# Normalised rows in four buffers, and stacking transfers split by heads

**Trace summary.** One profiled execution on the slowest core, in us unless ns is written; L12 is line 12 of the kernel. 1 busy time (PEld: TensorE's weight loads), 2 busy tenths in 40 slices (PEclk: granted clock), 3 DMA queues, 4 the chain that ended last, 5 costly groups with the idle time before them and its releaser, 6 DMA issues. The chain is left out here.

```text
span 3317.5 us, 33475 instructions
## 1 busy us (share of the span) xinstructions
PE 2682.7 (81%) x10168; PEld 1332.2 (40%) x10168; DVE 2057.7 (62%) x2761; ACT 1275.5 (38%) x2148; POOL 1228.3 (37%) x725
## 2 busy tenths in 40 slices
PE   5788888988259999947787888888888663899994
PEld 3233343433235555523333343433343232455552
DVE  2677777776332222215989889898989974222224
ACT  1354444455122222225545454555545423222221
POOL 2112222211225555502534444443434642455552
PEclk7799999899669999968999999999999896899997
DMA  4433123330441111120000000000000005311114
GB/s 86 55 46 46 33 39 46 46 45 14 178 164 45 43 44 45 40 85 19 0 19 7 19 7 19 25 0 25 1 7 7 0 18 214 141 44 45 45 43 170
DMA packets 95709, 163.90 MB, mean 49 GB/s; under 512 B 14804, under 2 KB 64852, under 8 KB 93396
## 3 DMA queue, kind: packets, MB, share of 16 engines
q1 hardware_dynamic: 67320, 111.74, 14.0%
q0 software_dynamic: 13632, 37.24, 3.6%
q10 hardware_dynamic: 14592, 12.85, 1.2%
HBM read 96.78 MB, written 39.58 MB: 41 GB/s over the span
## 5 line engine op out<-in xcount | busy, mean ns | idle before, releaser
L863 POOL TENSOR_TENSOR mamba_drive<-mamba_dtx,mamba_b_bc 128x1280 f32<-128x1280 f32 x128 | 461.1, 3602 | 681.5 <-ACT mamba_b_bc L953 656.4
L989 DVE TENSOR_TENSOR_SCAN mamba_state<-mamba_decay,mamba_drive 128x2048 f32<-128x2048 f32 x128 | 574.9, 4492 | 71.2 <-POOL mamba_drive L863 39.1
L1674 PE MATMUL moe_h<-moe_w_all,moe_xs_t 128*128 x1136 | 538.1, 597 | 0.0
L1176 PE MATMUL mamba_ya<-mamba_state,mamba_ident 128*128 128x512 f32 x1024 | 483.1, 616 | 0.9 <-PEq L63 0.9
L450 DVE TENSOR_REDUCE att_negmax<-att_ring 128x1 f32<-128x512 f32 x512 | 346.3, 687 | 159.7 <-PE att_ring L578 147.6
L398 ACT ACTIVATE att_probs<-att_st 128x512 f32<-128x512 f32 x512 | 288.4, 598 | 245.9 <-PE att_st L603 126.6
L945 ACT ACTIVATE mamba_decay<-mamba_padded,mamba_a_neg 128x511 f32<-128x511 f32 x512 | 327.4, 712 | 142.6 <-DVE mamba_state L989 142.1
L1604 POOL TENSOR_TENSOR moe_hid<-moe_up,moe_sil 128x512 f32<-128x512 f32 x142 | 179.1, 1261 | 343.0 <-issue 314.6
L1176 PEld LDWEIGHTS mamba_ya<-mamba_state,mamba_ident 128*128 128x128 f32 x1024 | 202.8, 198 | 233.2 <-issue 226.0
L995 DVE TENSOR_TENSOR mamba_state<-mamba_state,mamba_cb 128x2048 f32<-128x2048 f32 x128 | 289.5, 2262 | 10.0 <-PE mamba_cb L1103 10.0
L1691 PE MATMUL moe_opx<-moe_w_all,moe_hid_t 128*128 x1136 | 282.2, 391 | 1.5 <-ACT moe_hid_t L1624 1.5
(11 more groups left out here) (238 smaller groups left out, 3696.7 us busy)
## 6 DMA issues: line engine op xcount, KB each, us to landing
moe_w_all<-in_w_all SPq DMA_DIRECT2D x16, 1536.0 KB, 18.6
att_q<-att_part SPq DMA_DIRECT2D x48, 256.0 KB, 8.8
att_k<-att_part SPq DMA_DIRECT2D x48, 256.0 KB, 8.0
moe_b_all<-in_b_all SPq DMA_DIRECT2D x16, 640.0 KB, 20.7
moe_x_rows<-x_rows SPq DMA_DIRECT2D x8, 1024.0 KB, 9.4
normed_rows<-moe_w_all ACTq DMA_DIRECT2D x8, 1024.0 KB, 14.2
mamba_expert_rows<-pair_rows SPq DMA_DIRECT2D x16, 512.0 KB, 4.4
moe_pair<-pair_rows SPq DMA_DIRECT2D x8, 1024.0 KB, 14.1
```

Source lines behind the costliest of these rows:

```text
L863: nc.gpsimd.tensor_tensor(drive[:, m % 2, :, 0:TP], source["dtx"][:, :, 0:TP], over_blocks(b_bc[:, m % 2, :], TP), ALU.mult).then_inc(t["d ...
L989: nc.vector.tensor_tensor_scan(flat(state[:, n % NSLOT, :, :]), flat(decay[:, n % 2, :, :]), flat(drive[:, n % 2, :, :]), 0.0, ALU.mult, A ...
L1176: last = nc.tensor.matmul(ya_banks[i], ident[:, :], state[:, n % NSLOT, i, :], start=False, stop=end_group)
L1674: last = nc.tensor.matmul(out[:, i % 2, :], xs_t[:, i % 2, c, :], w_all[:, bass.ds(e * WE + at + c * HID, HID)], start=(c == 0), stop=(c = ...
```

**Starting point.**

| | before |
|---|---|
| median of 3 runs | 3317.69 us (3316.79 to 3320.9) |
| profiled execution | 3319.26 us, span 3317.5 us |
| TensorE matmul busy | 2682.7 us (81%) |
| VectorE busy | 2057.7 us (62%) |
| ScalarE busy | 1275.5 us (38%) |
| GpSimd busy | 1228.3 us (37%) |
| stacking transfers (q and k) | 96 of 256 KB, median 8.8 and 8.0 us from issue to landing |
| stores of normalised rows | 8 of 1024 KB, median 14.2 us from issue to landing |
| expert weight loads | 16 of 1536 KB, median 18.6 us |

**Reference program.**

```python
h = layernorm(x) + positional_encoding          # attention, 16 heads of 16
q, k, v = (h @ W + b).reshape(b, s, 16, 16)     # for each of Wq, Wk, Wv
scores = einsum('bshd,bthd->bhst', q, k) / sqrt(16)
attn = softmax(scores)                          # then @ v, @ Wo
...
xt = layernorm(x).reshape(-1, 256)              # experts: 4096 tokens, 8 experts, top 2
logits = xt @ gate_w.T + gate_b
top_v, top_i = top_k(logits, 2)
h0, h1 = xt @ w0[e].T + b0[e], xt @ w1[e].T + b1[e]
out = (h0 * silu(h1)) @ w2[e].T + b2[e]         # for the two chosen experts, weighted
```

**Patch.** The stacking transfers are split in two by heads (0 to 7, 8 to 15), each half with its own semaphore. All twelve transfers of the first half are issued before those of the second. The first score waits for the first half; the end of the block waits for the second. The columns of Wq, Wk and their biases are laid out so that each chunk of 128 holds eight whole heads in order. In the expert stage the normalised rows get four buffers, one a group, and the waits for a buffer to come free go. The gate's result, which had stood behind them, gets its own tensor.

```diff
--- before.py
+++ after.py
@@ -248,7 +248,7 @@
         t = semaphores(nc, ctx, ["x_loaded", "x_stored", "dve_step", "var_ready", "rstd_ready", "x0b_ready", "out_base_ready",
                                  "hb_taken", "x1b_taken", "normed_y", "x2_base", "renewed", "norm_ready", "x1_ready", "out_ready", "h_ready",
                                  "tr_done", "xt_ready", "tok_done", "tok_used", "qk_done", "qk_in", "hi_ready", "mid_ready", "lo_ready",
-                                 "stacked", "ring_done", "ring_used", "nm_ready", *(f"nm_placed{g}" for g in range(NG)),
+                                 "stacked0", "stacked1", "ring_done", "ring_used", "nm_ready", *(f"nm_placed{g}" for g in range(NG)),
                                  "st_done", "probs_ready", "pv_done", "ot_ready"], after=setup)
         nm_placed = [t["nm_placed0"], t["nm_placed1"], t["nm_placed2"], t["nm_placed3"]]
 
@@ -310,17 +310,21 @@
                     if prologue:
 
                         ready, each = (t["hi_ready"], t["mid_ready"], t["lo_ready"]), (1, 1, DC)
-                        for part in range(3):
-                            for which, (piece, stack) in enumerate(((q_piece, other["q"]), (k_piece, other["k"]))):
-                                sp.wait_ge(ready[part], each[part] * (which + 1))
-                                for i in range(NPIECE):
-                                    if piece[i] == part:
-                                        sp.dma_start(stack[DH * i:DH * i + DH, :, :],
-                                                     parts[part][:, DC * which:DC * which + DC, :]).then_inc(t["stacked"], 16)
+                        for c in range(DC):
+                            heads = slice(c * (H // DC), (c + 1) * (H // DC))
+                            for part in range(3):
+                                for which, (piece, stack) in enumerate(((q_piece, other["q"]), (k_piece, other["k"]))):
+                                    if c == 0:
+                                        sp.wait_ge(ready[part], each[part] * (which + 1))
+                                    for i in range(NPIECE):
+                                        if piece[i] == part:
+                                            sp.dma_start(stack[DH * i:DH * i + DH, heads, :],
+                                                         parts[part][:, DC * which + c, :]).then_inc(t[f"stacked{c}"], 16)
                     if epilogue:
                         sp.wait_ge(t["out_ready"], 2)
                         sp.dma_start(token_major(x_out_d[bass.ds(last_row, S), :]), out[:, :, :]).then_inc(t["x_stored"], 16)
                     if prologue:
+                        sp.wait_ge(t["stacked1"], 16 * 2 * NPIECE)
                         sp.wait_ge(nm_placed[0], 32)
                     if epilogue:
                         sp.wait_ge(t["x_stored"], 16)
@@ -573,7 +577,7 @@
                         n = (u + LEAD) % UNITS
                         hh, q = n // TT, n % TT
                         if n == 0:
-                            pe.wait_ge(t["stacked"], 16 * 2 * NPIECE)
+                            pe.wait_ge(t["stacked0"], 16 * 2 * NPIECE)
                         ring_free(("scores", u))
                         nc.tensor.matmul(bank(("scores", u)), source["q"][0:96, hh, q * P:(q + 1) * P], source["k"][0:96, hh, :],
                                          start=True, stop=True).then_inc(t["ring_done"], 1)
@@ -1285,10 +1289,10 @@
     vareps, negmean, rstd, shift = [sb(n, [P, NGROUP, GT], F32) for n in ("ln_vareps", "ln_negmean", "ln_rstd", "ln_shift")]
     neghalf = sb("ln_neghalf", [P, GT], F32)
     late = w_all[:, (E // 2) * WE:E * WE]
-    n_normed, n_x_t = 2 * GT * D, QUAD * DC * S
-    normed = late[:, 0:n_normed].rearrange("p (k q d) -> p k q d", k=2, q=GT)
+    n_normed, n_x_t = NT * D, QUAD * DC * S
+    normed = late[:, 0:n_normed].rearrange("p (k q d) -> p k q d", k=NGROUP, q=GT)
     x_t = late[:, n_normed:n_normed + n_x_t].rearrange("p (s c n) -> p s c n", s=QUAD, c=DC)
-    l_t = late[:, n_normed + n_x_t:n_normed + n_x_t + 2 * S].rearrange("p (h n) -> p h n", h=2)
+    l_t = sb("l_t", [P, 2, S], F32)
     logit, mark_rank, is_first, is_second = [sb(n, [P, NT, E], F32) for n in ("logit", "mark_rank", "is_first", "is_second")]
     chosen = sb("chosen", [P, NT, E], BF16)
     top, second, best, exp_d, den = [sb(n, [P, NT], F32) for n in ("top", "second", "best", "exp_d", "den")]
@@ -1348,16 +1352,12 @@
             nc.gpsimd.memset(one_row[:, :], 1.0).then_inc(t["pool_filled"], 1)
             pool.wait_ge(t["pool_filled"], 3)
             for g in range(NGROUP):
-                k = g % 2
                 pool.wait_ge(t["var_ready"], g + 1)
                 nc.gpsimd.tensor_tensor(rstd[:, g, :], vareps[:, g, :], neghalf[:, :], ALU.pow).then_inc(t["rstd_ready"], 1)
                 pool.wait_ge(t["rstd_ready"], 2 * g + 1)
                 nc.gpsimd.tensor_tensor(shift[:, g, :], negmean[:, g, :], rstd[:, g, :], ALU.mult).then_inc(t["rstd_ready"], 1)
-                if g >= 2:
-                    pool.wait_ge(rows_stored[g - 2], 16)
-                    pool.wait_ge(t["tr_done"], 2 * DC * (g - 1))
                 for q in BY_POOL:
-                    nc.gpsimd.tensor_scalar(normed[:, k, q, :], x_rows[:, g * GT + q, :], mv[:, g, q, 0:1], rstd[:, g, q:q + 1],
+                    nc.gpsimd.tensor_scalar(normed[:, g, q, :], x_rows[:, g * GT + q, :], mv[:, g, q, 0:1], rstd[:, g, q:q + 1],
                                             ALU.subtract, ALU.mult).then_inc(t["pool_normed"], 1)
 
         @block.scalar
@@ -1372,16 +1372,12 @@
             def store_normed(g):
                 act.wait_ge(t["act_normed"], len(BY_ACT) * (g + 1))
                 act.wait_ge(t["pool_normed"], len(BY_POOL) * (g + 1))
-                act.dma_start(token_major(normed_d[g * GT * P:(g + 1) * GT * P, :]), normed[:, g % 2, :, :]).then_inc(rows_stored[g], 16)
+                act.dma_start(token_major(normed_d[g * GT * P:(g + 1) * GT * P, :]), normed[:, g, :, :]).then_inc(rows_stored[g], 16)
 
             for g in range(NGROUP):
-                k = g % 2
                 act.wait_ge(t["rstd_ready"], 2 * g + 2)
-                if g >= 2:
-                    act.wait_ge(rows_stored[g - 2], 16)
-                    act.wait_ge(t["tr_done"], 2 * DC * (g - 1))
                 for q in BY_ACT:
-                    nc.scalar.activation(normed[:, k, q, :], x_rows[:, g * GT + q, :], ACT.Identity, scale=rstd[:, g, q:q + 1],
+                    nc.scalar.activation(normed[:, g, q, :], x_rows[:, g * GT + q, :], ACT.Identity, scale=rstd[:, g, q:q + 1],
                                          bias=shift[:, g, q:q + 1]).then_inc(t["act_normed"], 1)
                 if g:
                     take_transposed(2 * g - 2)
@@ -1511,7 +1507,7 @@
                 for c in range(DC):
                     for q in range(TT):
                         last = nc.tensor.transpose(tp[:, DC * (j % 2) + c, q * P:(q + 1) * P],
-                                                   normed[:, g % 2, TT * second_part + q, c * P:(c + 1) * P], ident[:, :])
+                                                   normed[:, g, TT * second_part + q, c * P:(c + 1) * P], ident[:, :])
                     last.then_inc(t["tr_done"], 1)
 
             def gate_quad(half):
@@ -1767,7 +1763,7 @@
 
 
     c, d, j = np.meshgrid(np.arange(DC), np.arange(DH), np.arange(8), indexing="ij")
-    perm = ((2 * j + c) * DH + d).reshape(-1)
+    perm = ((8 * c + j) * DH + d).reshape(-1)
     pick = np.zeros((96, 2 * NS, P), np.float32)
     for part in range(3):
         pick[32 * part + np.arange(2 * NS), np.arange(2 * NS)] = 1.0
```

**After the run.** Change in run time: -0.45%.

The changed kernel took 3305.41 us (median of 5 runs, 3300.16 to 3308.05), the kernel before 3320.15 us (5 runs, 3316.79 to 3321.75). The ratio is 0.9955, with a 95% interval of 0.9941 to 0.9970. The change is faster by 0.45%, or 15 us, where 42 us had been forecast.

What follows compares the result with a forecast made beforehand. The prediction took waits to bound the kernel: TensorE's for stacking and two for row buffers ahead of serial work. 3317.7 - 10 - 32 = 3275.7 us; it predicted 3275 us, range 3268 to 3292 us.

Steps and rivals of the forecast that it cites:

- The first attention phase: First phase with scores: TensorE's 10.67 us wait for the last stacking transfer goes, as heads 0 to 5 need one half; 10 us off.
- The rival: Stacking transfers: half-size packets take as long as whole ones, attention loses 8 us, kernel 3294 us; no separate chance given.
- comes off whole, twice: 32 us: Expert stages: group 2's buffer waits of 16.17 and 15.76 us vanish in full, since all behind them is serial.
- nothing there: Later attention phases: first score comes long after the transfers, so no stacking wait and no change in time.
- The forecast's rivals: Slow half-size packets (3294 us); with stores and weight loads also colliding in routing, both 16 us return (3326 us); slower 0.03.

**Why the prediction was right in its direction and wrong in its size.**

The forecast was 3275 us, a gain of 42 us (10 in the first attention phase, 32 in the two routing stages); measured were 3305 us and a gain of 15 us. The main cause is an issue of a store that held ScalarE up for 9.28 and 8.01 us in the routing stages. Of the missing time about 18 us lie in the two routing stages and 10 us in the later attention phases.

**The first attention phase: right.** It was said that the first score waits 10.67 us for stacking, needs only heads 0 to 5, and would find its half landed: 10 us off. The wait is gone and the phase is 11.2 us shorter, apart from a start 2.5 us earlier. The rival, that a packet of half the bytes takes as long as a whole one, did not come about: the engines moved 113 GB/s with either size, and the first half landed in time.

**The routing stages: the wait was right, "comes off whole, twice: 32 us" was the step that failed.** It was said that groups 2 and 3 wait 16.17 and 15.76 us for the first stores to land and give their buffers back, and that four buffers take this off in full. They did remove the wait. But with the wait gone ScalarE came to issue its third store while the first two, 1024 KB each, were still under way among the weight loads, and that issue held ScalarE for 9.28 us in the first stage and 8.01 us in the second. It stood ahead of the copies and normalisations that everything behind waits for. The stages got 6.6 and 7.8 us shorter, 14.4 us together instead of 32. This is the main cause of the missed size, and it is shown: with the four stores issued by SyncE instead and nothing else changed, the stages were 16.4 and 16.7 us shorter than before and the kernel took 3283.15 us. Writing the same bytes in runs of 8 KB, still from ScalarE, also removed the hold-up (0.33 to 0.38 us an issue) and gave stages of the same length to 0.2 us, in one run whose rows lie in another order than the experts need. Why a third such issue is held up, by the number of its pieces or by their slower landing, stays open. The forecast checked when the stores would land against the end of the block; it did not ask what issuing them would cost the engine that issues. The old buffer wait had spaced the stores: in the kernel before no store was issued before the one two ahead had landed, and its third issue took 0.37 us.

**The later attention phases: "nothing there" was wrong by 10 us.** It was reasoned from where the first score stands, long after the transfers, and no wait for stacking came up there. But the stacking transfers share the DMA engines with a small one, the 4 KB of negated maxima that the scores of the core need, and the new order makes SyncE hold back the second halves until the first half's last part has been issued. The engines idle first and are busy longer at the end, just where the small transfer falls. TensorE waited 10.9 us for it in five places, against 4.0 us in three before. Its clock fell behind three of these waits, its matmuls took 5.7 us longer over these phases, and it was idle for 4.3 us more. With the halved transfers alone the first phase's gain and this loss cancelled: 3316.38 us, ratio 1.0002. With both halves of each bf16 part issued as soon as that part was ready, the same transfers in another order, the waits fell to 5.5 us and the later phases from 767.6 to 754.0 us. So the order is shown as the cause; that the loss goes by these waits and the clock behind them is read from the traces and not tested apart.

With both causes removed (SyncE issues the stores, and only the first phase issues half by half) the kernel took 3268.06 us. The first phase was 11.3 us shorter than before and the routing stages 17.1 and 17.2 us, so the forecast gains were there to be had; another 9.6 us came from later phases that nobody had forecast to gain, and their reason is open. The forecast's rivals came near the two places, stores and weight loads meeting in routing and the second half landing late, but priced them as delays of landings: neither an engine held up at its own issue nor a small transfer behind the halves was among them.

**What to carry to other kernels.**

A buffer wait also paces the queue behind it. Before taking it away, count what will then be in flight on the issuing engine's queue: if that engine also computes, give bulk stores to one that doesn't, or write them in longer runs. When transfers are split so that one half comes early, look at what else must get through while the other half runs: a 4 KB transfer on the path of TensorE cost its wait here and some of the clock with it. And a gain in a stage that runs once has to be set against a loss in the phases that repeat.

**What the runs showed of the hardware that was not expected.**

- An issue of a 1024 KB store on ScalarE's queue, in rows of 1 KB and beside weight loads, took 0.4 us for the first and second, 7.1 to 10.8 us for the third and 0.4 to 2.3 us for the fourth, in all six stages of the three kernels traced that issued the third 14 to 16 us after the first. ScalarE did nothing in that time. In the changed kernel the third issue ended before the first store had landed. With 8 KB runs all four took 0.33 to 0.38 us.
- The same stores landed in 10.6 us instead of 21.6 when written in 8 KB runs, and the weight loads beside them in 28.3 us instead of 21.1: the queue with the larger pieces got through faster at the other's cost.
- A 4 KB transfer issued into the stacking transfers took 8.7 us to land; one of the same kind in the first phase, issued when they were done, took 1.8 us.
- Phases can repeat closely and then part. In two kernels with the old attention code the first four later phases took 88.51, 92.53, 93.78 and 97.87 us in one and 88.80, 92.54, 93.76 and 97.84 us in the other. In two with the halved transfers the first three took 85.42, 98.82 and 93.81 us against 85.54, 98.78 and 93.84 us, but the fourth 102.22 us at a mean granted clock of 0.90 against 99.14 us at 0.95.
